# Side factors spread by GpSimd, remainder multiplied first, head packed by quarters

**Profile.** The page is one execution under the profiler, slowest core; times in us unless marked ns, Lnnn a source line. Parts: engine busy times, 40 slices in busy tenths (PEclk is TensorE's granted clock), DMA queues, the critical chain, the costliest instruction groups (busy, mean ns, idle before and its releaser), DMA issues.

```text
span 125.5 us, 1443 instructions
## 1 busy us (share of the span) xinstructions
PE 105.6 (84%) x470; PEld 73.5 (59%) x470; DVE 81.3 (65%) x158; ACT 78.9 (63%) x61; POOL 0.2 (0%) x4
## 2 busy tenths in 40 slices
PE   0004999999998889999896999999889999999941
PEld 0003752676885746576575574775579677777920
DVE  6806969498986937538448676466398266935561
ACT  0406469856475938569678687696696999950000
POOL 0000000000000000000000000000000000000000
PEclk9999995589999999999999999999999999999995
DMA  3999999999999999999999999999999999700000
GB/s 94 447 402 360 434 418 419 422 415 421 434 428 434 436 428 413 418 423 444 423 434 434 428 423 418 428 439 423 434 407 410 428 407 407 253 5 5 0 0 9
DMA packets 4923, 44.87 MB, mean 358 GB/s; under 512 B 554, under 2 KB 938, under 8 KB 2347
## 3 DMA queue, kind: packets, MB, share of 16 engines
q1 hardware_dynamic: 4754, 44.57, 85.4%
q10 hardware_dynamic: 162, 0.21, 0.5%
HBM read 44.77 MB, written 0.00 MB: 357 GB/s over the span
## 4 chain that ended last, share of the span: by engine, by line
DMA 62%; PE 23%; issue 6%; DVE 6%; ACT 0%; SPq 0%; ACTq 0%; DVEq 0%
DMA x_ring<-x_main 45%; DMA x_ring<-x_last 16%; PE ft L244 10%; PE ft L245 8%; DVE x_unit L352 3%; PE bc L266 1%; PE bc L263 1%; PE bc L259 1%; PE bc L260 1%; PE bc L257 1%; PE ft L251 0%; DVE w_low L346 0%; ACT low_copy L215 0%; DVE mixed L372 0%; DVE bc L367 0%
## 5 line engine op out<-in xcount | busy, mean ns | idle before, releaser
L215 ACT ACTIVATE low_copy<-x_ring 128x4096 uint8<-128x4096 uint16 (+7 forms) x28 | 73.9, 2639 | 29.0 <-DMA x_ring<-x_main 26.7
L244 PE MATMUL ft<-x_unit,w_high 128*128 128x512 f32 (+1 forms) x200 | 72.3, 376 | 15.5 <-DVE x_unit L352 15.5
L352 DVE CAST x_unit<-x_ring 128x1024 fp32r<-128x1024 f32 (+3 forms) x84 | 52.3, 658 | 28.1 <-DMA x_ring<-x_main 22.8
L245 PE MATMUL ft<-x_unit,w_low 128*128 128x512 f32 (+1 forms) x200 | 68.7, 358 | 0.0
L244 PEld LDWEIGHTS ft<-x_unit,w_high 128*128 128x128 f32 x200 | 39.1, 196 | 33.0 <-issue 15.6
L245 PEld LDWEIGHTS ft<-x_unit,w_low 128*128 128x128 f32 x200 | 39.3, 197 | 4.7
L346 DVE TENSOR_TENSOR w_low<-w_sb,w_cut 128x512 fp32r<-128x512 f32 x10 | 6.8, 684 | 0.0
L215 ACT ACTIVATION_READ_ACCUMULATOR low_copy<-x_ring 128x1 f32 (+1 forms) x28 | 5.2, 187 | 0.0
L381 DVE TENSOR_SCALAR l<-bc 32x256 f32<-32x256 f32 (+1 forms) x5 | 1.8, 357 | 5.2 <-PE bc L260 5.2
L280 PE MATMUL bc<-ut,ones_row 1*128 1x512 f32 x8 | 5.1, 798 | 0.0
L251 PE MATMUL ft<-xr_sb,small_sb 9*128 (+2 forms) x10 | 4.8, 554 | 0.0
(11 more groups left out here) (26 smaller groups left out, 21.3 us busy)
## 6 DMA issues: line engine op xcount, KB each, us to landing
x_ring<-x_main SPq DMA_DIRECT2D x15, 2048.0 KB, 21.8
x_ring<-x_last SPq DMA_DIRECT2D x2, 2048.0 KB, 20.5
x_ring<-x_last SPq DMA_DIRECT2D x3, 1024.0 KB, 18.2
w_sb<-w_main SPq DMA_DIRECT2D x5, 512.0 KB, 15.3
x_ring<-x_last SPq DMA_DIRECT2D x1, 768.0 KB, 19.7
x_ring<-x_last SPq DMA_DIRECT2D x1, 640.0 KB, 16.8
x_ring<-x_last SPq DMA_DIRECT2D x1, 512.0 KB, 17.7
x_ring<-x_last SPq DMA_DIRECT2D x2, 256.0 KB, 18.5
```

Of the source, the lines that this page charges most:

```text
L215: nc.scalar.activation(low_copy[:, buf, 0:b - a], low, ACT.Copy, accum_out=place).then_inc(checked, 1)
L244: nc.tensor.matmul(bank, w_high[:, w0 + t], x[:, t], start=start and t == 0, stop=False)
L245: mm = nc.tensor.matmul(bank, w_low[:, w0 + t], x[:, t], start=False, stop=stop and t == tiles - 1)
L352: nc.vector.tensor_copy(x_unit[:, buf, 0:b - a], x_ring[:, a:b]).then_inc(converted, 1)
```

**Starting point.**

- time, median of 3 runs: 126.97 us (126.93 to 127.41)
- the profiled execution: time, span: 127.24 us, 125.5 us
- PE busy: 105.6 us (84%)
- DVE busy: 81.3 us (65%)
- ACT busy: 78.9 us (63%)
- POOL busy: 0.2 us
- mean granted clock of PE: 0.958
- moved by DMA: 44.87 MB, 358 GB/s over the span
- the chain that ended last: DMA 62%, PE 23%, issue 6%, DVE 6%

**Task.**

```python
w = w_in @ W_ft + b_ft            # 1024 x 5128 times 5128 x 128
b = b_in @ W_ft + b_ft
l0 = us * concatenate([w, b], axis=1) + them * concatenate([b, w], axis=1)
l0 = clip(l0, 0.0, 1.0)           # 1024 x 256
l1 = clip(l0 @ W1 + b1, 0.0, 1.0) # 1024 x 32
l2 = clip(l1 @ W2 + b2, 0.0, 1.0) # 1024 x 32
return l2 @ Wo + bo               # 1024 x 1
```

**Patch.** The factors of the two sides are no longer spread over 128 partitions by eight TensorE passes in the first group and copied by ScalarE; GpSimd broadcasts them instead, into the same tile. The remainder of 8 features and the bias of the large layer, one matmul into each bank somewhere in its group, now open all five banks before the first unit (a bank for each half of the last group). The weights of the first and second head layer are used for four quarters of a group's rows at a time: the first layer writes quarter q to partitions 32q to 32q+31, with one quarter of the columns for each of eight matmuls, and the second and third use block-diagonal weights, built by GpSimd, over all 128 partitions. Their biases come as a separate matmul that opens the sum. The first slot of x and w comes in two parts, with their own checks. The mix runs in one go behind unit 3 (in the groups and in the first half); the head is one to two units earlier, in the second half as before. `by_us` moves from PSUM to SBUF.

```diff
-HEAD_AT = ((5, 7, 9), (3, 5, 7))
-MIX_AFTER = ({1: (0,), 2: (1,), 3: (2,), 4: (3,)}, {1: (0, 1, 2, 3)})
-CLIP_AFTER = ((6, 8, 9), (4, 6, 8))
+HEAD_AT = ((4, 6, 8), (3, 5, 7))
+MIX_AFTER = (3, 1)
+CLIP_AFTER = ((6, 8), (4, 6, 8))
...
+Q = P // L2
...
+FIRST_CUTS = (0, 4, 8, 16, 24, 32, 40)
+FIRST = list(zip(FIRST_CUTS, FIRST_CUTS[1:]))
...
-        l1 = sb("l1", [P, GR])
-        l2 = sb("l2", [P, GR])
-        y_sb = sb("y_sb", [1, ROWS])
-
-        ft = ctx.enter_context(nc.psum_tensor("ft", [P, GROUPS, GC], F32))
-        bc = ctx.enter_context(nc.psum_tensor("bc", [P, 4, 512], F32))
-        by_us = bc[:, 3, :]
+        l1 = sb("l1", [P, GR // Q])
+        l2 = sb("l2", [P, GR // Q])
+        y_sb = sb("y_sb", [Q, ROWS // Q])
+
+        ft = ctx.enter_context(nc.psum_tensor("ft", [P, STREAMS, GC], F32))
+        bc = ctx.enter_context(nc.psum_tensor("bc", [P, 3, 512], F32))
...
+        head_bias = [bias_sb[:, 0:P], bias_sb[:, P:2 * P], bias_sb[:, 2 * P:2 * P + Q]]
+
+        def head_sums(i, n):
+            return bc[0:(P, P, Q)[i], i, 0:n // Q]
...
+            for k, (a, b) in enumerate(FIRST):
+                sp.dma_start(w_sb[:, a:b], w_main[:, a:b]).then_inc(w_landed[k], 16)
+                sp.dma_start(x_ring[:, GC * a:GC * b],
+                             x_main[0, :, a:b].rearrange("p t n -> p (t n)")).then_inc(first_landed[k], 16)
...
+        @block.gpsimd
+        def _(pool):
+            nc.gpsimd.memset(w2_sb[:, :], 0.0).then_inc(blocks_cleared, 1)
+            nc.gpsimd.memset(wo_sb[:, :], 0.0).then_inc(blocks_cleared, 1)
...
+            for q in range(Q):
+                rows = slice(L2 * q, L2 * q + L2)
+                nc.gpsimd.tensor_copy(w2_sb[rows, L3 * q:L3 * q + L3],
+                                      small_sb[rows, W2_AT:W2_AT + L3]).then_inc(blocks_set, 1)
+                nc.gpsimd.tensor_copy(wo_sb[rows, q:q + 1], small_sb[rows, WO_AT:WO_AT + 1]).then_inc(blocks_set, 1)
+            pool.wait_ge(blocks_set, 2 * Q)
+            pool.wait_ge(sides_landed, 16)
+            nc.gpsimd.partition_broadcast(ut[:, :, :].rearrange("p k n -> p (k n)"), sides_sb[:, :]).then_inc(ut_spread, 1)
...
-            act.dma_start(xr_sb[0:REM, :], x_rem).then_inc(rem_landed, 16)
+            for g in range(GROUPS):
+                act.dma_start(xr_sb[32 * g:32 * g + REM, :], x_rem[:, GC * g:GC * g + GC]).then_inc(rem_landed, 16)
...
-            def add_rem(bank, col, n, stop=False):
-
-                return nc.tensor.matmul(bank, w_rem, xr_sb[:, bass.ds(col, n)], start=False, stop=stop)
...
+            def begin_sums(bank, g, a=0, b=GC):
+
+                rows = slice(32 * g, 32 * g + REM + 1)
+                nc.tensor.matmul(bank, small_sb[rows, WR_AT:WR_AT + L1], xr_sb[rows, a:b], start=True, stop=False)
+
+            def add_bias(i, n):
+                nc.tensor.matmul(head_sums(i, n), head_bias[i], ones_row[:, 0:n // Q], start=True, stop=False)
+
+            def layer(i, s, n):
+
+                m = n // Q
+                sums = head_sums(i, n)
                 if i == 0:
...
+                    for q in range(Q):
+                        for side in range(2):
+                            x = l0[:, side, 0:n].rearrange("p (h q r) -> p h q r", q=Q, r=HR // Q)[:, :, q]
+                            mm = nc.tensor.matmul(sums[L2 * q:L2 * q + L2], w1[side], x, start=False, stop=side == 1)
+                    mm.then_inc(h1_done, 1)
                 if i == 1:
                     pe.wait_ge(l1_ready, s + 1)
-                    nc.tensor.matmul(bc[0:L3, 1, 0:n], w2, l1[:, 0:n], start=True, stop=True).then_inc(h2_done, 1)
+                    nc.tensor.matmul(sums, w2_sb[:, :], l1[:, 0:m], start=False, stop=True).then_inc(h2_done, 1)
                 if i == 2:
                     pe.wait_ge(l2_ready, s + 1)
-                    nc.tensor.matmul(bc[0:1, 2, 0:n], wo, l2[:, 0:n], start=True, stop=True).then_inc(hy_done, 1)
+                    nc.tensor.matmul(sums, wo_sb[:, :], l2[:, 0:m], start=False, stop=True).then_inc(hy_done, 1)
...
+            pe.wait_ge(small_landed, 16)
+            pe.wait_ge(rem_landed, 16 * GROUPS)
+            for g in range(FULL):
+                begin_sums(ft[:, g], g)
+            for h in range(2):
+                begin_sums(half_bank(h), FULL, HC * h, HC * h + HC)
             for u in range(UNITS):
...
-                if u == SLOT_UNITS - 1:
-                    pe.wait_ge(ones_set, 2)
-                    pe.wait_ge(sides_landed, 16)
-                    for h in range(4):
-                        nc.tensor.matmul(bc[:, h], ones_row[:, 0:P],
-                                         ut[0:1, h // 2, 512 * (h % 2):512 * (h % 2) + 512],
-                                         start=True, stop=True).then_inc(ut_spread, 1)
...
             last = STREAMS - 1
-            head_step(0, last, HR)
+            pe.wait_ge(y_ready, last)
+            for i in range(3):
+                add_bias(i, HR)
+            layer(0, last, HR)
             pe.wait_ge(low_maxed, 1)
             nc.tensor.matmul(low_total, low_max[:, :], ones_col[:, :], start=True, stop=True).then_inc(low_totalled, 1)
-            head_step(1, last, HR)
-            head_step(2, last, HR)
+            layer(1, last, HR)
+            layer(2, last, HR)
...
-            dve.wait_ge(ut_copied, 4)
+            dve.wait_ge(ut_spread, 1)
```

More of the change, by code:

```diff
@@ L65 @@
 FIRST_HALF = sum(b <= TILES for _, b, _ in HALF_UNITS)
-HEAD_AT = ((5, 7, 9), (3, 5, 7))
-MIX_AFTER = ({1: (0,), 2: (1,), 3: (2,), 4: (3,)}, {1: (0, 1, 2, 3)})
-CLIP_AFTER = ((6, 8, 9), (4, 6, 8))
-CHECKS = FULL * SLOTS + len(PIECES)
+HEAD_AT = ((4, 6, 8), (3, 5, 7))
+MIX_AFTER = (3, 1)
+CLIP_AFTER = ((6, 8), (4, 6, 8))
+CHECKED_FIRST = 6
+CHECKS = CHECKED_FIRST + (FULL - 1) * SLOTS + len(PIECES)
+Q = P // L2
 W1_AT = (0, L2)
@@ L75, with build @@
 WO_AT = W2_AT + L3
-B1_AT = WO_AT + 1
-WR_AT = B1_AT + L2
+WR_AT = WO_AT + 1
 SMALL = WR_AT + L1
-def build(nc, x_main, x_last, x_rem, w_main, small, sides, out):
+FIRST_CUTS = (0, 4, 8, 16, 24, 32, 40)
+FIRST = list(zip(FIRST_CUTS, FIRST_CUTS[1:]))
+def build(nc, x_main, x_last, x_rem, w_main, small, biases, sides, out):
     with ExitStack() as ctx:
@@ L95, in build @@
         x_unit = sb("x_unit", [P, BUFFERS, UNIT], F32R)
-        xr_sb = sb("xr_sb", [REM + 1, GROUPS * GC])
+        xr_sb = sb("xr_sb", [P, GC])
         small_sb = sb("small_sb", [P, SMALL])
+        w2_sb = sb("w2_sb", [P, Q * L3])
+        wo_sb = sb("wo_sb", [P, Q])
+        bias_sb = sb("bias_sb", [1, Q * (L2 + L3 + 1)])
         low_sums = sb("low_sums", [P, CHECKS])
@@ L103, in build @@
         redo = sb("redo", [1, 1], I32)
+        sides_sb = sb("sides_sb", [1, 2 * ROWS])
         ut = sb("ut", [P, 2, ROWS])
+        by_us = sb("by_us", [P, GC])
         by_them = sb("by_them", [P, GC])
@@ L107, in build, with half_bank @@
         l0 = sb("l0", [P, 2, GR])
-        l1 = sb("l1", [P, GR])
-        l2 = sb("l2", [P, GR])
-        y_sb = sb("y_sb", [1, ROWS])
-        ft = ctx.enter_context(nc.psum_tensor("ft", [P, GROUPS, GC], F32))
-        bc = ctx.enter_context(nc.psum_tensor("bc", [P, 4, 512], F32))
-        by_us = bc[:, 3, :]
+        l1 = sb("l1", [P, GR // Q])
[3 more added lines that the diff above has]
+        bc = ctx.enter_context(nc.psum_tensor("bc", [P, 3, 512], F32))
         low_total = ft[0:1, 1, 0:1]
         w1 = [small_sb[:, a:a + L2] for a in W1_AT]
[L118 to L121, removed]
+        head_bias = [bias_sb[:, 0:P], bias_sb[:, P:2 * P], bias_sb[:, 2 * P:2 * P + Q]]
+        def head_sums(i, n):
+            return bc[0:(P, P, Q)[i], i, 0:n // Q]
+        def half_bank(h):
+            return ft[:, FULL + h, 0:HC]
         x_landed = [sem(f"x_landed{c}") for c in range(SLOTS)]
+        first_landed = [sem(f"first_landed{k}") for k in range(len(FIRST))]
         piece_landed = [sem(f"piece_landed{k}") for k in range(len(PIECES))]
-        w_landed = [sem(f"w_landed{c}") for c in range(SLOTS)]
+        w_landed = [sem(f"w_landed{k}") for k in range(len(FIRST))]
         checked = sem("checked")
@@ L134, in build @@
         ones_set = sem("ones_set")
+        biases_landed = sem("biases_landed")
+        blocks_cleared = sem("blocks_cleared")
+        blocks_set = sem("blocks_set")
         ut_spread = sem("ut_spread")
-        ut_copied = sem("ut_copied")
         mix_step = sem("mix_step")
@@ L150, in build @@
         again_used = [sem(f"again_used{c}") for c in range(SLOTS)]
-        again_done = sem("again_done")
-        def half_bank(h):
-            return ft[:, (FULL + h) % GROUPS, 0:HC]
         block = ctx.enter_context(nc.Block())
@@ L161, in slot_free @@
                 sp.wait_ge(converted, UNITS * (r - 1) + SLOT_UNITS * (c + 1))
[L162 to L166, removed]
+                sp.wait_ge(checked, CHECKED_FIRST - SLOTS + SLOTS * (r - 1) + c + 1)
+            for k, (a, b) in enumerate(FIRST):
+                sp.dma_start(w_sb[:, a:b], w_main[:, a:b]).then_inc(w_landed[k], 16)
```

(159 more changed lines are left out.)

1 line of the change is left out of this document (removed).

**Forecast.** Transfers of x bound the kernel to about 108 us, and only shortening the last stretch, with TensorE and VectorE nearly gapless, helps. 1.2 - 0.6 + 0.2 = 0.8 us saved gives 126.2 us, range 124.6 to 127.6 us.

**Effect.** Change in run time: -2.6%.

The changed kernel takes 123.8 us (median of 4 runs, 123.58 to 123.93) against 127.02 us for the kernel before: a ratio of 0.9739 with a 95% interval of 0.9714 to 0.9764. That is 3.2 us faster, and faster than the predicted range.

What follows compares the result with a forecast made beforehand.

Steps and rivals of the forecast that it cites:

- the early part: Earlier start, sides by GpSimd and last 8 features at the front, where the stream of x sets the pace: counted as nothing.
- the price of the first layer: First head layer: eight matmul pairs in place of two, 0.2 us and less each for 64 and 32 columns.
- the tail gain only 0.2 us: Tail, 118.9 to 123.4 us: first-layer growth of 0.8 us, paid back by about 1.0 us from shorter steps and quicker mix.
- the overlap: First head layer: were the quarters to overlap in the array, the time would be nearer 124.5 us.
- the growth of 0.6 us: First layer for the stream before the last: grows from 0.9 to about 1.5 us, counted against the gain.
- the 1.2 us of the order: TensorE's unit at 108.75 us comes 1.2 us earlier: head one unit earlier, by_us in SBUF, mix in one gap.
- its way to slower: Three first layers at the end: pairs no cheaper than 0.33 us cost some 3.5 us more, about 129.5 us.
- The stream of x sets the pace: Transfers of x bound the kernel until about 108 us; only shortening the stretch after that shortens the kernel.
- begin its tiles later: Start of the kernel: TensorE will begin its tiles later; nothing counted for it.

**Why the prediction was wrong.**

The prediction forecast 126.2 us (124.6 to 127.6 us), a gain of 0.8 us; measured were 123.8 us and 3.2 us. It had the direction right, and it looked in the right stretch, the last group of rows. That group is multiplied in two halves; the mix of a half on VectorE and its three head steps on TensorE run between the units of tiles that are multiplied next, and those of the second half make the tail. The gain has three parts, the packed head (1.5 us), the order of the steps (0.6 to 0.9 us) and the early part (0.8 us); the prediction missed the first and the third.

**The main cause of the measured gain is the packed head, 1.5 of 3.2 us.** With the old head put back and all else as changed, the time is 125.28 us in place of 123.8 us. Its first layer is short because the four quarters go to four stretches of 32 partitions and run beside each other in TensorE's array: the 16 passes take 0.38 us with 64 columns each, and 1.01 us when the same matmuls all write the same 32 partitions, which alone costs 1.07 us of time (124.87 us). About 0.9 us of the 1.5 us are saved in the first half of the last group, and 0.5 us to the last copy in the tail, where the first layer went from 0.64 to 0.43 us, the third from 0.39 to 0.24 us and each clip from 0.29 to 0.20 us.

**The step that failed is the price of the first layer.** The prediction took its eight pairs of passes as running one after the other, at 0.2 us or less a pair, scaled down by columns from pairs of 256 and 128 columns, so that the layer would grow from 0.9 to 1.5 us and the tail gain only 0.2 us. The layer shrank, from 0.98 to 0.38 us with a group's 256 rows and from 0.56 to 0.28 us with 128. That the pairs would line up was an assumption that no row could bear out, since in the kernel before no small matmul stood next to one that writes other partitions. The prediction named the overlap as a case at 124.5 us and left it outside its range. Its sum has a slip besides: the 0.9 us that the growth of 0.6 us starts from are the layer with 256 rows, whose growth the 1.2 us of the order were said to hold already. Without that second count the forecast is 125.6 us, still 1.8 us too long. (And 126.2 + 3.5 us, its way to slower, is 129.7 and not 129.5 us.) The Trainium skill (TensorE: Matmul & The Clock Gate, Part 3, Packing small matmuls) says that small matmuls can run concurrently in the array, the column tile of each given by the PSUM partition (0, 32, 64 or 96) at which its output starts, and gives 2.38 times for three tiles of 32 columns. The trace agrees, with 1.01 / 0.38 = 2.7 times for four.

**The order was right in its mechanism and nearly in its size.** The prediction held that the third head step, one unit earlier, lets VectorE mix earlier, and counted 1.2 us to the unit behind the second half's mix. The order alone, put into the kernel before, brought this unit 0.99 us earlier, or 1.15 us counted from the arrival of the last group's data, which came 0.16 us later there; the kernel gained 0.9 us (126.13 us). With the old order put back into the changed kernel it took 0.6 us more (124.39 us): with a short head there is less to gain from its place. In the changed kernel that unit came 2.66 us earlier, because arrival and packing add to it.

**The early part was counted as nothing and is worth 0.8 us.** "The stream of x sets the pace" was true up to 107 us, but it was taken as if the stream could not change. With the sides through TensorE, the remainder inside the groups and the first slot in one part, the changed kernel took 124.57 us, and the last group's first piece came at 90.66 us in place of 89.91 us. In its first 16 us the DMA engines moved 341 GB/s, in the changed kernel 349 GB/s, at the same busy share, which would be 0.3 us of the stream; but the 0.7 us show in the arrivals only from 50 us on, and not up to 46 us. The first slot's two parts are not the cause (123.71 us with one part). Nor is it late room for the data in the first group: with the order alone in the kernel before, a transfer there was issued as early as in the changed kernel (27.03 against 27.09 us), and the data still came late. Whether it is the load of the sides, the four smaller transfers of the remainder or TensorE's earlier work stays open. TensorE did not begin its tiles later, as the prediction said, but at 10.89 us against 11.24 us; with the first slot in one part it began at 12.60 us, and the kernel was no slower for it.

**A small part of the profile's difference is the clock.** In the profiled execution of before, the granted clock was at its full 2.4 GHz to 121 us and at 0.50 of it (1.2 GHz) from 122 us on, after a stretch from 119 to 121 us in which TensorE was busy for 0.70 us. The last two matmul pairs of its tail took

```profile
121.63 0.53 PE bc L263 x2
...
122.52 0.60 PE bc L266 x2
```

With the same old head at full clock they took 0.42 and 0.39 us, in the changed kernel with the old head and in the kernel before with the order alone. From the start of the last mix to the end of the last copy these two took 4.06 us, the kernel before 4.38 us and the changed kernel 3.42 us. So of the 0.96 us between the two traces, 0.64 us are the packing and 0.32 us that clock. Whether the clock falls there in every execution of the kernel before was not seen; if so, 0.3 us of the 0.9 us that the order alone gained are the clock's.

**What to carry to other kernels.**

A small layer with 32 outputs can be worked for four quarters of its rows at once: each written to its own 32 partitions, they ran 2.7 times as fast as on the same partitions, and the VectorE step behind it, over all partitions with a quarter of the columns, went from 0.41 to 0.23 us. When TensorE and VectorE take turns at the end of a stream, the place of a step in their orders can be worth most of a unit (0.9 of 0.95 us here), and less once the step itself is short (0.6 us). A stream that is called the bound is not for that fixed: three early edits, counted as nothing, brought its last part 0.7 us sooner, and which of them did it, and how, was not found.

**What the runs showed of the hardware.**

The packed matmuls overlapped although each quarter's four passes are issued together, quarter after quarter, and although the passes have only 64 or 32 columns (0.38 and 0.28 us for 16).

GpSimd's broadcast held up a VectorE copy. The timeline of the kernel after:

```profile
8.62 2.33 POOL L230 PARTITION_BROADCAST ut<-sides_sb  x1 [2.27 <-DMA sides_sb<-sides]
...
8.82 2.40 DVE L367 CAST w_high<-w_cut 128x512 fp32r<-128x512 f32 x1
...
13.40 0.43 DVE L367 CAST w_high<-w_cut 128x512 fp32r<-128x512 f32 x1
```

The same copy takes 0.43 us when GpSimd is idle and 2.40 us when it starts 0.2 us into the broadcast; it ends 0.27 us after it. With the old order in the changed kernel the copy began 0.1 us before the broadcast and took its 0.43 us, and the subtraction behind it, which began inside the broadcast, took 2.64 us in place of 0.68 us. The Trainium skill (SBUF — State Buffer, summary of rules for kernel authors) says that of a VectorE instruction in its two-port mode and a GpSimd one the second to issue is blocked until the first is done; the trace agrees that the second waits. That rule names a mode which the trace does not show. In the changed kernel it cost nothing that lasts: at 17.00 us VectorE had again waited 2.57 us for data.
